# Contexts of the first message phase as six passes of high and low parts, in a new order of all engines

## The edit

Each context becomes one `product` of high and low parts over two sides, six fp32r passes in place of the two full fp32 products. ScalarE copies each side and `deltaT` to a high part; GpSimd subtracts it from each side, and VectorE subtracts it from `deltaT`. The low parts take the places of the whole values. TensorE waits for the low parts. On TensorE, B's second linear moves ahead of A's first context, and B's third linear ahead of A's second. The orders of ScalarE, VectorE and GpSimd in the cycle take up the new steps; the lines between `norm1.dve_stats` and `B1.dve_side(dve, k, 1, 0)` in VectorE's cycle, among them `A1.dve_scale_context(dve, k + 1, 0)`, `B1.dve_side(dve, k, 0, 0)` and `B1.dve_side(dve, k, 0, 1)` in this order, stay as they are. Lead-in and lead-out get the same steps.

```diff
@@ -1444,20 +1444,25 @@
         self.rstd = sb("rstd", [P, G])
         self.r = sb("r", [P, G])
         self.q = sb("q", [P, G])
+        self.side_hi = [sb(f"{n}_hi", [P, G, D], F32R) for n in ("hl", "hr")]
 
...
 class SidePlaces:
 
 
     def __init__(self, core, ctx, tag):
-        def sb(name, shape):
-            return ctx.enter_context(core.nc.sbuf_tensor(f"{tag}_{name}", shape, F32))
-
-        self.left = sb("hl", [P, G, D])
-        self.right = sb("hr", [P, G, D])
+        def sb(name, shape, dt=F32):
+            return ctx.enter_context(core.nc.sbuf_tensor(f"{tag}_{name}", shape, dt))
+
+
+        with ExitStack() as inner:
+            whole = lambda name, shape: inner.enter_context(core.nc.sbuf_tensor(f"{tag}_{name}", shape, F32))
+            self.side, self.ET = [whole("hl", [P, G, D]), whole("hr", [P, G, D])], whole("deltaT", [P, G, 2, P])
+        self.side_lo = [sb("hl_lo", [P, G, D], F32R), sb("hr_lo", [P, G, D], F32R)]
+        self.ET_lo = sb("deltaT_lo", [P, G, 2, P], F32R)
         self.self_ = sb("hs", [P, G, D])
         self.self_bias = sb("hs_bias", [P, G, D])
-        self.ET = sb("deltaT", [P, G, 2, P])
+        self.ET_hi = sb("deltaT_hi", [P, G, 2, P], F32R)
...
         if g == 0:
-            pe.wait_ge(self.ET_ready.sem, at(self.ET_ready, k, 1))
-        for n in (2 + 3 * g, 3 + 3 * g):
-
-            pe.wait_ge(self.free[n % 2].sem, at(self.free[n % 2], k, n // 2 + 1))
+            pe.wait_ge(self.ET_lo_ready.sem, at(self.ET_lo_ready, k, 1))
+        pe.wait_ge(self.side_lo_ready.sem, at(self.side_lo_ready, k, 2 * g + 2))
         pe.wait_ge(self.ctx_free.sem, at(self.ctx_free, k, g))
-        nc.tensor.matmul(self.ctx[:, 0:D], self.ET[:, g, 0, :], self.left[:, g, :], start=True, stop=False)
-        nc.tensor.matmul(self.ctx[:, 0:D], self.ET[:, g, 1, :], self.right[:, g, :], start=False, stop=True
-                         ).then_inc(self.ctx_full.sem, 1)
+        product(nc, self.ctx[:, 0:D], [(self.ET_hi[:, g, i, :], self.ET_lo[:, g, i, :]) for i in range(2)],
+                [(self.side_hi[i][:, g, :], self.side_lo[i][:, g, :]) for i in range(2)]).then_inc(self.ctx_full.sem, 1)
...
+    def act_side_high(self, act, k, g, i):
+
+        n = 2 + 3 * g + i
+        act.wait_ge(self.free[n % 2].sem, at(self.free[n % 2], k, n // 2 + 1))
+        self.nc.scalar.activation(self.side_hi[i][:, g, :], self.sides[i][:, g, :], ACT.Copy
+                                  ).then_inc(self.side_hi_ready.sem, 1)
+
+    def act_delta_t_high(self, act, k):
+
+        act.wait_ge(self.ET_ready.sem, at(self.ET_ready, k, 1))
+        self.nc.scalar.activation(self.ET_hi[:, :, :, :], self.ET[:, :, :, :], ACT.Copy
+                                  ).then_inc(self.ET_hi_ready.sem, 1)
...
+    def dve_delta_t_low(self, dve, k):
+
+        dve.wait_ge(self.ET_hi_ready.sem, at(self.ET_hi_ready, k, 1))
+        self.nc.vector.tensor_tensor(self.ET_lo[:, :, :, :], self.ET[:, :, :, :],
+                                     self.ET_hi[:, :, :, :].bitcast(F32), ALU.subtract
+                                     ).then_inc(self.ET_lo_ready.sem, 1)
...
+    def pool_side_low(self, pool, k, g, i):
+
+        pool.wait_ge(self.side_hi_ready.sem, at(self.side_hi_ready, k, 2 * g + i + 1))
+        self.nc.gpsimd.tensor_tensor(self.side_lo[i][:, g, :], self.sides[i][:, g, :],
+                                     self.side_hi[i][:, g, :].bitcast(F32), ALU.subtract
+                                     ).then_inc(self.side_lo_ready.sem, 1)
...
                 A1.pe_linears(pe, k + 1, 1, (0,))
                 A1.pe_transpose_delta(pe, k + 1)
                 A1.pe_linears(pe, k + 1, 1, (1, 2))
-                B1.pe_linears(pe, k, 0, (0,))
+                B1.pe_linears(pe, k, 0, (0, 1))
                 A1.pe_context(pe, k + 1, 0)
-                B1.pe_linears(pe, k, 0, (1,))
+                B1.pe_linears(pe, k, 0, (2,))
                 A1.pe_context(pe, k + 1, 1)
-                B1.pe_linears(pe, k, 0, (2,))
                 B1.pe_linears(pe, k, 1, (0,))
                 B1.pe_transpose_delta(pe, k)
                 B1.pe_linears(pe, k, 1, (1, 2))
...
                 A1.act_exps(act, k + 1)
                 B1.act_h(act, k)
                 A1.act_self(act, k + 1, 0)
+                A1.act_side_high(act, k + 1, 0, 0)
+                A1.act_side_high(act, k + 1, 0, 1)
+                A1.act_side_high(act, k + 1, 1, 0)
                 B1.act_exps(act, k)
+                A1.act_delta_t_high(act, k + 1)
+                A1.act_side_high(act, k + 1, 1, 1)
+                A1.act_self(act, k + 1, 1)
                 if more:
                     norm1.act_rstd(act, k + 2)
                 else:
                     norm2.act_rstd(act, 0)
-                A1.act_self(act, k + 1, 1)
                 if not more:
                     splits2.act_high(act, 0, 2)
+                B1.act_side_high(act, k, 0, 0)
+                B1.act_side_high(act, k, 0, 1)
                 B1.act_self(act, k, 0)
-                A1.act_rstd(act, k + 1)
                 if not more:
                     splits2.act_high(act, 2, 3)
+                B1.act_side_high(act, k, 1, 0)
+                B1.act_delta_t_high(act, k)
+                B1.act_side_high(act, k, 1, 1)
+                A1.act_rstd(act, k + 1)
                 B1.act_self(act, k, 1)
...
@@ -2324,11 +2373,12 @@
                     B1.dve_normalise(dve, k - 1)
                 A1.dve_side(dve, k + 1, 1, 0)
                 B1.dve_row_max(dve, k)
+                A1.dve_triangles(dve, k + 1)
+                B1.dve_negate(dve, k)
                 B1.dve_low_h(dve, k)
-                B1.dve_negate(dve, k)
-                A1.dve_triangles(dve, k + 1)
                 A1.dve_side(dve, k + 1, 1, 1)
                 B1.dve_edges(dve, k, parity)
+                A1.dve_delta_t_low(dve, k + 1)
                 B1.dve_diagonal(dve, k)
                 if more:
                     norm1.dve_stats(dve, k + 2, parity)
@@ -2349,10 +2399,11 @@
                 B1.dve_side(dve, k, 1, 0)
                 A1.dve_scale_context(dve, k + 1, 1)
                 A1.dve_stats(dve, k + 1, 1)
+                B1.dve_triangles(dve, k)
                 A1.dve_aggregate(dve, k + 1, 0)
                 B1.dve_side(dve, k, 1, 1)
                 A1.dve_aggregate(dve, k + 1, 1)
-                B1.dve_triangles(dve, k)
+                B1.dve_delta_t_low(dve, k)
                 A1.dve_normalise(dve, k + 1)
...
@@ -2485,14 +2538,22 @@
         def _(pool):
             def cycle_1(k, late):
                 A1.pool_self_bias(pool, k + 1)
+                A1.pool_side_low(pool, k + 1, 0, 0)
+                A1.pool_side_low(pool, k + 1, 0, 1)
                 A1.pool_add_self(pool, k + 1, 0)
+                A1.pool_side_low(pool, k + 1, 1, 0)
                 if late:
                     B1.final_relu(pool, nc.gpsimd, k - 1)
+                A1.pool_side_low(pool, k + 1, 1, 1)
                 A1.pool_add_self(pool, k + 1, 1)
                 B1.pool_self_bias(pool, k)
+                B1.pool_side_low(pool, k, 0, 0)
+                B1.pool_side_low(pool, k, 0, 1)
                 B1.pool_add_self(pool, k, 0)
                 if late:
                     B1.final_add(pool, nc.gpsimd, k - 1)
+                B1.pool_side_low(pool, k, 1, 0)
+                B1.pool_side_low(pool, k, 1, 1)
                 B1.pool_add_self(pool, k, 1)
```

More of the change, by code:

```diff
@@ L1500, in __init__ @@
         if kind == 1:
-            self.left, self.right, self.self_, self.self_bias = own.left, own.right, own.self_, own.self_bias
+            self.self_, self.self_bias = own.self_, own.self_bias
             self.ET, self.junk, self.sum_e, self.sum_d = own.ET, own.junk, own.sum_e, own.sum_d
+            self.sides, self.side_hi, self.side_lo = own.side, places.side_hi, own.side_lo
+            self.ET_hi, self.ET_lo = own.ET_hi, own.ET_lo
             self.diag, self.diag_r, self.row_max, self.shift = own.diag, own.diag_r, own.row_max, own.shift
@@ L1519, in __init__ @@
             self.ET_ready = sig("deltaT_ready", 1)
+            self.ET_hi_ready = sig("deltaT_hi_ready", 1)
+            self.ET_lo_ready = sig("deltaT_lo_ready", 1)
+            self.side_hi_ready = sig("side_hi_ready", 2 * G)
+            self.side_lo_ready = sig("side_lo_ready", 2 * G)
             self.diag_ready = sig("diag_ready", 1)
@@ L1830, in dve_side @@
         dve.wait_ge(self.full[n % 2].sem, at(self.full[n % 2], k, n // 2 + 1))
-        self.nc.vector.tensor_tensor((self.left, self.right)[i][:, g, :], self.ring[n % 2][:, 0:D],
+        self.nc.vector.tensor_tensor(self.sides[i][:, g, :], self.ring[n % 2][:, 0:D],
                                      self.biases[i], ALU.add).then_inc(self.free[n % 2].sem, 1)
@@ L1925, in dve_normalise @@
                                            ).then_inc(self.t_ready.sem, 1)
[L1929 to L1932, removed]
     def pool_self_bias(self, pool, k):
@@ L2272, in _ @@
             A1.act_self(act, 0, 0)
```

(27 more changed lines are left out.)

## The computation

```python
u = jnp.einsum('bid,bjd->bij', h, h) / temper
a = jax.nn.softmax(u, axis=-1)
delta = a * adjacency_matrix
attn = delta / (jnp.sum(delta, axis=-1, keepdims=True) + 1e-10)
hl = h @ wl.T + b_l
hs = h @ ws.T + b_s
hr = h @ wr.T + b_r
diag_a = jnp.diagonal(attn, axis1=1, axis2=2)
ctx = jnp.einsum('bij,bjd->bid', attn * upper, hl) + diag_a[..., None] * hs + jnp.einsum('bij,bjd->bid', attn * lower, hr)
mean = ctx.mean(-1, keepdims=True)
var = ctx.var(-1, keepdims=True)
o = (ctx - mean) / jnp.sqrt(var + LN_EPS) * g + beta
return (jax.nn.relu(o), None)
```

## Baseline

| | us |
|---|---|
| median of 3 runs (lowest to highest) | 3077.26 (3076.59 to 3077.69) |
| the profiled execution's own time | 3077.25 |
| span of its profile | 3075.2 |
| TensorE matmul busy, of the span | 3011.9 (98%) |
| VectorE busy | 2404.0 (78%) |
| ScalarE busy | 1649.7 (54%) |
| GpSimd busy | 1066.7 (35%) |

### Its profile

The page is one execution under the profiler, slowest core; times in us unless marked ns, Lnnn a source line. Parts: engine busy times, 40 slices in busy tenths (PEclk is TensorE's granted clock), DMA queues, the critical chain, the costliest instruction groups (busy, mean ns, idle before and its releaser), DMA issues.

```text
span 3075.2 us, 80909 instructions
## 1 busy us (share of the span) xinstructions
PE 3011.9 (98%) x27200; PEld 2778.0 (90%) x27200; DVE 2404.0 (78%) x5046; ACT 1649.7 (54%) x5686; POOL 1066.7 (35%) x1097
## 2 busy tenths in 40 slices
PE   8999999988999999999999999999999989999998
PEld 7999999978999999999988999999999979999997
DVE  7888888876878877877787777777777777777776
ACT  6888888873333333333333333333333448888887
POOL 3333333323434344444433222222222224444443
PEclk9999999999999999999999999999999999999999
DMA  4111111112110111111012111111111111111110
GB/s 148 48 44 47 41 48 44 41 39 79 39 41 29 41 39 36 34 39 41 29 42 76 40 51 51 51 51 51 45 40 51 52 41 55 53 55 53 48 55 33
DMA packets 145230, 149.21 MB, mean 49 GB/s; under 512 B 9744, under 2 KB 142736, under 8 KB 145168
## 3 DMA queue, kind: packets, MB, share of 16 engines
q1 hardware_dynamic: 145168, 148.42, 15.4%
HBM read 98.05 MB, written 50.33 MB: 48 GB/s over the span
## 4 chain that ended last, share of the span: by engine, by line
PE 74%; DVE 1%; issue 1%; ACT 1%; POOL 0%; POOLq 0%; DVEq 0%; ACTq 0%
PE second_ring L111 7%; PE first_ring L111 7%; PE first_ring L112 6%; PE first_ring L113 6%; PE second_ring L113 6%; PE second_ring L112 6%; PE l_front L111 4%; PE l_front L113 3%; PE l_front L112 3%; PE l_back L726 3%; PE first_U L1689 2%; PE second_U L1689 2%; PE l_SO L717 2%; PE l_back L750 2%; PE first_ctx L1702 1%; PE second_U L1633 1%
## 5 line engine op out<-in xcount | busy, mean ns | idle before, releaser
L916 ACT ACTIVATE l_probs<-l_s,l_s_shift 128x128 f32<-128x128 f32 x1536 | 594.7, 396 | 26.4 <-DVE l_s_shift L1092 26.4
L916 ACT ACTIVATION_READ_ACCUMULATOR l_probs<-l_s,l_s_shift 128x1 f32 x1536 | 299.1, 195 | 0.0
L111 PE MATMUL second_ring<-graph_weight_hi,second_hT_hi 128*128 128x384 f32 x768 | 281.8, 367 | 0.3 <-DVE second_hT_lo L1776 0.3
L923 ACT ACTIVATE l_probsT<-l_back 128x512 f32<-128x512 f32 x384 | 216.9, 598 | 107.4 <-PE l_back L726 106.6
L111 PE MATMUL first_ring<-graph_weight_hi,first_hT_hi 128*128 128x384 f32 x768 | 267.0, 348 | 0.8 <-DVE first_hr L1831 0.8
L113 PE MATMUL first_ring<-graph_weight_hi,first_hT_lo 128*128 128x384 f32 x768 | 258.5, 337 | 0.0
L112 PE MATMUL first_ring<-graph_weight_lo,first_hT_hi 128*128 128x384 f32 x768 | 258.4, 337 | 0.0
L113 PE MATMUL second_ring<-graph_weight_hi,second_hT_lo 128*128 128x384 f32 x768 | 258.0, 336 | 0.0
L112 PE MATMUL second_ring<-graph_weight_lo,second_hT_hi 128*128 128x384 f32 x768 | 257.7, 336 | 0.0
L1973 POOL TENSOR_SCALAR second_t<-second_t 128x768 f32<-128x768 f32 x63 | 174.8, 2775 | 214.0 <-DVE second_t L1923 214.0
L1083 DVE TENSOR_TENSOR l_s<-l_SO,l_bias 128x1536 f32<-128x1536 f32 x128 | 224.1, 1751 | 30.9 <-PE l_SO L717 27.9
(11 more groups left out here) (222 smaller groups left out, 9610.7 us busy)
## 6 DMA issues: line engine op xcount, KB each, us to landing
x_mid<-x SPq DMA_DIRECT2D x96, 384.0 KB, 2.5
x<-x_mid SPq DMA_DIRECT2D x96, 384.0 KB, 3.2
x<-in_x SPq DMA_DIRECT2D x32, 384.0 KB, 3.3
out<-x SPq DMA_DIRECT2D x32, 384.0 KB, 2.5
l_adj<-in_adj SPq DMA_DIRECT2D x64, 128.0 KB, 2.9
first_adj<-in_adj SPq DMA_DIRECT2D x64, 128.0 KB, 2.4
second_adj<-in_adj SPq DMA_DIRECT2D x64, 128.0 KB, 2.1
first_adjT<-in_adjT SPq DMA_DIRECT2D x32, 128.0 KB, 2.7
```

The costliest lines, as they stand in the source:

```text
L111: nc.tensor.matmul(out, lh, rh, start=c == 0, stop=False)
L916: ins = nc.scalar.activation(probs[:, g, r, c, :], s[:, g, r, c, :], ACT.Exp, bias=s_shift[:, g, r, c:c + 1], accum_out=s_sum[:, g, c, r:r ...
L923: nc.scalar.activation(probsT[:, g, c].rearrange("p r k -> p (r k)"), back[slot][:, :], ACT.Copy).then_inc(back_free[slot].sem, 1)
```

## Timing with the edit

Change in run time: +1.6%.

The changed kernel takes 3127.28 us (3126.46 to 3127.76, four runs) against 3077.03 us for the kernel before on the same chip: 1.0162 times as long, 95% interval 1.015 to 1.0175, or 50 us more.

A forecast was written before the change was run, and what follows sets the result against it. TensorE, with no idle time, was taken to bound the first message phase. Sum: 3077 - 26 (saving net of restarts) + 42 (slot wait) + 6 (splits, later low half of h) = 3099 us, range 3080 to 3115.

The forecast's parts named there:

- a new wait for a ring slot: TensorE at B's third linear: waits for VectorE's scaling and side, about 1.35 us in each of 31 cycles, +42 us.
- The saving: TensorE's contexts: six passes save 0.26 us each over 128 contexts, about 32 us, net -26 us.
- the case that no wait opens: VectorE's release of the ring slot comes early enough, the saving stands: 3052 us; chance of faster 0.15.
- The restarts: TensorE, B's two contexts per cycle: 0.09 us back behind short full-precision products, 6 us over 32 cycles.
- may cost 0.2 us per cycle more: In-order splits on ScalarE and the later low half of h on VectorE: 0.2 us per cycle, +6 us.
- VectorE's and GpSimd's added work otherwise finds room: VectorE and GpSimd: their added work otherwise fits, with no time of its own in the sum.

## Looking back

### Why the prediction was right on the direction and short by more than half on the size

The prediction was 22 us more, 3099 us; measured were 50 us more, 3127 us.

- **The main cause: a new wait for a ring slot, opened by the order of TensorE alone.** The prediction said that B's third linear, now right behind A's first context, must wait until VectorE has scaled that context and then freed the slot with B's first side, 1.35 us in each of 31 cycles. The changed kernel's stretch from that context to the linear is 2.44 us where six passes need 1.05: 1.39 us. Over 31 cycles that is 43 us, against 42 predicted. With the new order of TensorE put alone into the kernel before, without any high or low parts, the time was 3123.0 us against 3076.6, +46. With VectorE's release moved ahead of the scaling in the changed kernel, the slot wait was gone and the time was 3100.4 us, -27; the rest of the gain was lost to a new wait of 0.6 us per cycle, in which B's first context stood for the low part of B's `deltaT`.
- **The saving was right.** It was put at 0.26 us per context from the starts, 26 us in all behind the restarts (128 times 0.26 is 33 and not the 32 written, and the time given for the case that no wait opens, 3052, should read 3051; neither changes the account); the six passes take 1.05 us where the full products took 1.30, and with the full products put back (on high parts only) A's two contexts grew by 0.50 us per cycle. The Trainium skill, "FP8 and Floating Point Precision", section "TensorE Precision Notes", has a true fp32 product as four passes, so two would be eight. The trace agrees roughly: 1.30 us for the two products and 1.05 for six passes, a ratio of 0.81 where six of eight would be 0.75. A reduced pass takes 0.174 us, and an eighth of 1.30 is 0.16.
- **The restarts were right.** They were put at 0.09 us for each product of passes behind short full-precision work. The first pass of B's contexts shows it: 1222.63 to 1222.91 is 0.28, where the next are 0.18 and 0.17 apart. Two more per cycle, of about 0.1 us each, come behind the new waits, and were not in the sum.

```profile
1222.63 0.44 PE L111 MATMUL second_ctx<-second_hl_hi,second_deltaT_hi 128*128 128x384 f32 x1
1222.91 0.34 PE L112 MATMUL second_ctx<-second_hl_lo,second_deltaT_hi 128*128 128x384 f32 x1
1223.09 0.34 PE L113 MATMUL second_ctx<-second_hl_hi,second_deltaT_lo 128*128 128x384 f32 x1
1223.26 0.33 PE L111 MATMUL second_ctx<-second_hr_hi,second_deltaT_hi 128*128 128x384 f32 x1
...
1224.22 1.60 PE L1644 MATMUL first_U<-first_hT 128*128 128x128 f32 x12 [0.27 <-ACT first_hT L1723]
```

- **The step that failed first: "may cost 0.2 us per cycle more".** This term, for the in-order splits on ScalarE and the later low half of h, was 6 us. Measured per cycle: 0.43 ahead of A's Gram, 0.17 ahead of B's first linear and 0.2 of restarts behind the waits, 0.8 us or 25 us over 31 cycles. The row of the Gram above shows the larger part: passes 0.17 us apart would let it start at 1223.78, and it starts at 1224.22. With ScalarE's h copies moved ahead of the self part and nothing else, the time fell from 3127.3 to 3115.8 us, so ScalarE's order cost 11.5 us. ScalarE was busy for 369 of the 800 us from 760 to 1560: it was late and not full.
- **The step that failed next: the sum had no term for the ends of the phase.** They cost 9 us: 1.2 ahead of B's first Gram, 3.4 in the last cycle, 2.4 in the first steps of the next layer and 1.9 spread over the rest of it. Of the 2.4, 1.4 is one wait for the low half of h in the next layer (3.53 us against 2.13). The largest piece is the hand-over in the last cycle, where TensorE waits for VectorE to free the context bank. In the kernel before, TensorE waited 0.80 us there:

```profile
1599.82 0.88 PE L1665 MATMUL second_ctx<-second_hl,second_deltaT 128*128 128x384 f32 x2 [0.80 <-DVE x L1878]
```

and VectorE did this:

```profile
1596.79 0.87 DVE L1914 TENSOR_SCALAR first_t<-x,first_moments,first_rstd 128x384 f32<-128x384 f32 x2
1597.58 1.35 DVE L192 TENSOR_TENSOR graph_weight_lo<-weight_raw,graph_weight_hi 128x1152 fp32r<-128x1152 f32 x1
1599.05 0.62 DVE L1878 SCALAR_TENSOR_TENSOR x<-second_ctx,second_r,second_hs 128x384 f32<-128x384 f32 x1
```

The timeline of VectorE there in the changed kernel:

```profile
1638.74 1.10 DVE L1866 TENSOR_TENSOR second_deltaT_lo<-second_deltaT,second_deltaT_hi 128x512 fp32r<-128x512 f32 x1
1639.77 2.25 DVE L1942 TENSOR_SCALAR first_t<-x,first_moments,first_rstd 128x384 f32<-128x384 f32 x2
1641.94 2.14 DVE L192 TENSOR_TENSOR graph_weight_lo<-weight_raw,graph_weight_hi 128x1152 fp32r<-128x1152 f32 x1
1644.01 0.60 DVE L1906 SCALAR_TENSOR_TENSOR x<-second_ctx,second_r,second_hs 128x384 f32<-128x384 f32 x1
```

and of TensorE:

```profile
1644.76 0.48 PE L111 MATMUL second_ctx<-second_hl_hi,second_deltaT_hi 128*128 128x384 f32 x1 [3.53 <-DVE x L1906]
1645.04 0.52 PE L112 MATMUL second_ctx<-second_hl_lo,second_deltaT_hi 128*128 128x384 f32 x1
1645.36 0.52 PE L113 MATMUL second_ctx<-second_hl_hi,second_deltaT_lo 128*128 128x384 f32 x1
```

VectorE has one instruction more ahead of the scaling, the low part of `deltaT`, and the two that it had before take 2.25 and 2.14 us in place of 0.87 and 1.35. The wait grows by 2.7 us. Behind it the passes are 0.32 us apart and not 0.17, some 0.7 us more for the six: the granted clock of the stretch 1644.8 to 1646.6 us is 0.54, near 1.2 GHz where 2.4 is full. No run changed the order of this hand-over, so this part is read and not tested.
- **"VectorE's and GpSimd's added work otherwise finds room" was right for their busy shares and wrong for their timing.** GpSimd had room for its new subtractions, but VectorE's own instructions became longer beside them. In the phase, the means of B's masked edges went from 0.28 to 0.77 us and of A's normalising from 0.87 to 2.01 us for its pair. VectorE's busy time over the kernel grew by 101 us, while the 64 new subtractions of `deltaT` at 0.68 are 44. That such an overlap can cost kernel time was shown once the slot wait was out of the way, with VectorE's release moved ahead of the scaling and ScalarE's h copies ahead of the self part: with GpSimd's final add moved so that its subtraction no longer starts together with VectorE's for the low part of B's `deltaT`, the latter fell from 1.52 to 0.69 us and the kernel from 3090.8 to 3068.2 us, 9 us below the kernel before. So the six passes do pay here, with three steps moved: one on VectorE, one on ScalarE and one on GpSimd.
- Together: 25 us of small waits and restarts in 31 cycles where the sum had 6, and 9 us of ends where it had nothing, which is the 28 us between 3099 and 3127. The small waits ahead of B's first linear and at the first Gram were read from traces and not tested.

### What to carry to other kernels

Where two buffers turn in a ring, moving a product up on TensorE moves its claim on the buffer as well: look for who frees that slot and what stands ahead of the release in that engine's order, before counting what the move saves. When work is handed to engines with idle time, check each in-order queue at the point where the bounding engine waits for it, and check whether the two engines' instructions now run at the same time; busy shares show neither. Price the hand-over between phases by itself, as its order differs from the cycle's.

### What the runs showed of the hardware

- VectorE's subtraction of two SBUF tensors of 128x512 took 1.52 us when it started 0.04 us behind GpSimd's of 128x384 (which took 1.01), and 0.69 us with GpSimd idle at its start. GpSimd's next subtraction, which started 0.60 us before VectorE's had ended, took 1.47 us, where the same one took 1.09 in the run without this overlap. The Trainium skill, "SBUF — State Buffer", section "Who interferes with whom", has a VectorE instruction with two SBUF inputs contend with a GpSimd instruction that reads SBUF, and calls the contention an exclusive lock. These rows agree roughly: GpSimd's remaining 0.97 us and then 0.69 would be 1.66, and 1.52 was measured. But A's subtraction of the same shape took 0.68 us inside GpSimd's rectifying of 2.81 us, so being on at the same time does not always cost; GpSimd's spans are rough, and what tells the cases apart stays open.
- Two full fp32 products of 384 columns took 1.30 us and six reduced passes 1.05; behind short full-precision products the first reduced pass took 0.26 us to the next instead of 0.17.
- After 3.53 us of idle time in the changed kernel TensorE came back at about half its clock (granted 0.54 from 1644.8 us, 0.50 from 1646.6 to 1648) and was at 1.00 again in the stretch from 1649 us; after the waits of 1.2 us in each cycle the clock stayed at 1.00.
